# First cross attention: four heads of a tile summed into one 128x128 block, maxima spread by a selector matmul

**Profiler page.** The page is one execution under the profiler, slowest core; times in us unless marked ns, Lnnn a source line. Parts: engine busy times, 40 slices in busy tenths (PEclk is TensorE's granted clock), DMA queues, the critical chain, the costliest instruction groups (busy, mean ns, idle before and its releaser), DMA issues. The chain is left out here.

```text
span 740.9 us, 8513 instructions
## 1 busy us (share of the span) xinstructions
PE 606.7 (82%) x2933; PEld 359.2 (48%) x2933; DVE 474.0 (64%) x817; ACT 296.7 (40%) x502; POOL 84.2 (11%) x127
## 2 busy tenths in 40 slices
PE   3997889895756877799998888999999999775446
PEld 3443577773532433446666654455455445333225
DVE  2566555555677776744445287988988897717654
ACT  2243243532432211142222355776776766124320
POOL 1011212102033210100000110001001010002010
PEclk9999899997969888899999767999999999898555
DMA  8000000000020000202220200000000000000000
GB/s 306 4 0 0 1 1 0 0 1 0 1 86 1 1 1 1 74 15 78 78 65 0 61 1 0 1 0 1 0 1 0 1 0 1 0 0 1 0 0 29
DMA packets 11280, 15.07 MB, mean 20 GB/s; under 512 B 2800, under 2 KB 7664, under 8 KB 11120
## 3 DMA queue, kind: packets, MB, share of 16 engines
q1 hardware_dynamic: 11248, 14.65, 6.2%
HBM read 14.12 MB, written 0.52 MB: 20 GB/s over the span
## 5 line engine op out<-in xcount | busy, mean ns | idle before, releaser
L1289 POOL TENSOR_TENSOR l_rs<-l_var,nhalf 128x4 f32<-128x4 f32 x16 | 18.9, 1182 | 225.0 <-ACT l_var L1468 125.6
L1020 ACT ACTIVATE m_sg<-psum 128x512 f32<-128x512 f32 x32 | 19.0, 597 | 58.4 <-PE psum L1119 58.4
L1055 DVE TENSOR_TENSOR m_fT<-m_sg,psum 128x512 f32<-128x512 f32 x32 | 21.9, 687 | 32.0 <-ACT m_sg L1020 31.9
L859 ACT ACTIVATE x_eT<-psum 128x1024 f32<-128x1024 f32 x16 | 15.5, 1021 | 58.7 <-PE psum L891 58.7
L1118 PE MATMUL psum<-xT,m_wg 128*128 128x512 f32 x64 | 34.0, 614 | 1.4 <-DVE m_fT L1055 1.4
L808 DVE RECIPROCAL x_rden<-psum 128x512 f32<-128x512 f32 x8 | 26.9, 3356 | 12.8 <-PE psum L902 12.8
L1127 PEld LDWEIGHTS psum<-m_wd,m_fT 128*128 128x128 f32 x256 | 30.8, 192 | 6.7 <-issue 6.7
L1119 PE MATMUL psum<-xT,m_wu 128*128 128x512 f32 x64 | 33.4, 605 | 0.0
L1127 PE MATMUL psum<-m_wd,m_fT 128*128 (+1 forms) x256 | 30.9, 275 | 0.0
L1660 PE MATMUL psum<-l_xn,l_wf 128*128 128x512 f32 x64 | 29.4, 602 | 1.4 <-issue 1.2
L1432 ACT ACTIVATE l_q<-psum,l_ucol 128x512 f32<-128x512 f32 x24 | 16.3, 680 | 34.0 <-PE psum L1624 34.0
(11 more groups left out here) (321 smaller groups left out, 1426.3 us busy)
## 6 DMA issues: line engine op xcount, KB each, us to landing
l_wqkv<-in_lwqkv_dram SPq DMA_DIRECT2D x4, 384.0 KB, 3.7
m_wg<-in_mwg_dram SPq DMA_DIRECT2D x8, 128.0 KB, 2.3
m_wu<-in_mwu_dram SPq DMA_DIRECT2D x8, 128.0 KB, 2.6
m_wd<-in_mwd_dram SPq DMA_DIRECT2D x1, 1024.0 KB, 7.2
l_wf<-in_lwf_dram SPq DMA_DIRECT2D x4, 256.0 KB, 4.1
l_wm<-in_lwm_dram SPq DMA_DIRECT2D x4, 256.0 KB, 4.6
xres<-in_x_dram SPq DMA_DIRECT2D x1, 512.0 KB, 3.8
p_wkT<-in_pwkT_dram SPq DMA_DIRECT2D x1, 512.0 KB, 4.0
```

The source lines that it names most:

```text
L1055: dve.tensor_tensor(fT[:, j, n], sg[:, n % 2], psum[:, 2 + n % 2], ALU.mult).then_inc(fr, 1)
```

**Old kernel.**

- time, median of 3 runs: 738.18 us (737.23 to 742.25)
- the profiled execution: its own time, its span: 742.72 us, 740.9 us
- busy in the span: PE, VectorE (DVE), ScalarE (ACT), GpSimd (POOL): 606.7, 474.0, 296.7, 84.2 us
- the pipeline of the first cross attention: from 222.8 us (first scores) to 307 us
- its stretch from 244 to 286 us: PE, DVE, ACT busy, granted clock: 33.3, 31.5, 7.8 us of 42; 0.83

**Task.**

```python
def _L0_xattn_ref(q, k, v, Wq, bq, Wk, bk, Wv, bv, Wo, bo):   # q = layernorm(x), k = v = context
    H, D = 16, 8
    qh = (q @ Wq.T + bq).reshape(B, Nq, H, D).transpose(0, 2, 1, 3)
    kh = (k @ Wk.T + bk).reshape(B, Nkv, H, D).transpose(0, 2, 1, 3)
    vh = (v @ Wv.T + bv).reshape(B, Nkv, H, D).transpose(0, 2, 1, 3)
    attn = softmax(einsum('bhqd,bhkd->bhqk', qh, kh) * D ** -0.5, axis=-1)
    out = einsum('bhqk,bhkd->bhqd', attn, vh).transpose(0, 2, 1, 3).reshape(B, Nq, 128)
    return out @ Wo.T + bo
...
x = x + _L0_xattn_ref(_layernorm(x, axis=-1), ctx_1024, ctx_1024, ...)
```

**Patch.** A tile's four heads now share one 32-row block of a 128x128 result. The values of a head are read through a window into the zero-padded value tile that is shifted by 8 columns for each head, so that four accumulating matmuls put four heads side by side; `strip`, a row of zeros with 8 ones in it, does the same for the denominators. Reciprocal, division and the output projection are 128x128, the projection by the plain Wo. ScalarE copies the turned maxima to SBUF, and a selector (`minus`, -1 in the row of a head) spreads them in sixteen matmuls of 32x128 for a batch, where VectorE made `x_nm` and four matmuls of 32x512 with ones followed. The maxima are taken in two instructions for a batch rather than four, the turned maxima move to bank 3 and the values to bank 5, and the order of the pieces within a slot changes. Outside of this stage one load is exchanged (Wo as 128x128 for the padded 128x512), and the layout on the host with it.

```diff
@@ -732,27 +731,20 @@
 
         qT, kT = sb("x_qT", [P, NB * P]), S.x0kT
         vpad = sb("x_v", [P, NB, XH, XG * XD])
-        km, qm, nm = sb("x_km", [P, 2, XG, P]), sb("x_qm", [P, 2, XG, P]), sb("x_nm", [P, 2, XG, P])
-        mx = sb("x_max", [P, 2, 2 * XH])
+        km, qm = sb("x_km", [P, 2, XG, P]), sb("x_qm", [P, 2, XG, P])
+        mx, mxT, minus = sb("x_max", [P, 2, 2 * XH]), sb("x_maxT", [P, 2, P]), sb("x_minus", [P, XG, P])
+        strip = sb("x_strip", [P, (2 * XG - 1) * XD])
         eT = sb("x_eT", [P, 2, XT, XG, P])
-        rden, att = sb("x_rden", [P, 2, XT, P]), sb("x_att", [P, 2, XT, P])
+        rden, att = sb("x_rden", [P, 2, P]), sb("x_att", [P, 2, P])
         N = Norm(sem, "x")
         zeros, vps, vr, qps, qTr, xb = (sem(n) for n in (
             "x_zeros", "x_v_psum", "x_v", "x_q_psum", "x_qT", "x_x_bo"))
-        kmr, qmr, s_in, mxr, t_in, nmr, b_in, ex, d_in, rd, v_in, attr, y_in, y_out = (sem(n) for n in (
-            "xl_km", "xl_qm", "xl_s_psum", "xl_max", "xl_maxT", "xl_minus_max", "xl_sT_psum", "xl_eT", "xl_den_psum",
+        kmr, qmr, s_in, mxr, t_in, mtr, b_in, ex, d_in, rd, v_in, attr, y_in, y_out = (sem(n) for n in (
+            "xl_km", "xl_qm", "xl_s_psum", "xl_max", "xl_maxT_psum", "xl_maxT", "xl_sT_psum", "xl_eT", "xl_den_psum",
             "xl_rden", "xl_num_psum", "xl_att", "xl_y_psum", "xl_x"))
-        MAXT = 4
-        LAST = NB - 1
-
-        def den_bank(b):
-            return 4 if b == LAST else 0
-
-        def num_bank(b):
-            return 5 if b == LAST else 1
-
-        def out_bank(b):
-            return 6 if b == LAST else 2
+        SC, SCT = 0, 4
+        DEN, OUT, MAXT, NUM = 0, 1, 3, 5
+        SLOTS = NB + 3
 
         with nc.Block() as block:
             @block.sync
@@ -777,10 +769,14 @@
                     masked(qm, qT, b).then_inc(qmr, 1)
 
                 pool.memset(mx[:], 0.0).then_inc(zeros, 1)
+                pool.memset(strip[:, 0:(XG - 1) * XD], 0.0)
+                pool.memset(strip[:, (XG - 1) * XD:XG * XD], 1.0)
+                pool.memset(strip[:, XG * XD:], 0.0).then_inc(zeros, 1)
                 pool.wait_ge(S.kT_made, 2)
                 pool.wait_ge(S.in_x0, 16 * 10)
                 keys(0)
                 norm_pool(pool, S, N, EPS_OUTER)
+                pool.tensor_copy(minus[:], S.headmask[:, XG:2 * XG, None].broadcast_to([P, XG, P])).then_inc(zeros, 1)
                 keys(1)
                 queries(0)
                 for b in range(1, NB):
@@ -790,30 +786,23 @@
 
             @block.vector
             def _(dve):
-                def maximum(b, t):
-                    s = psum[:, t].rearrange("p (h n) -> p h n", h=XG)
-                    dve.wait_ge(s_in, XT * b + t + 1)
-                    dve.tensor_reduce(mx[:, b % 2, t * XG:(t + 1) * XG], s, AX.X, ALU.max).then_inc(mxr, 1)
-
-                def minus(b):
-                    dve.wait_ge(t_in, b + 1)
-                    if b > 1:
-                        dve.wait_ge(b_in, XT * (b - 1))
-                    dve.tensor_tensor(nm[:, b % 2], psum[:, MAXT, None, 0:P].broadcast_to([P, XG, P]),
-                                      S.headmask[:, XG:2 * XG, None].broadcast_to([P, XG, P]), ALU.mult).then_inc(nmr, 1)
+                def maximum(b, i):
+                    s = psum[:, SC + 2 * i:SC + 2 * i + 2].rearrange("p t (h n) -> p (t h) n", h=XG)
+                    dve.wait_ge(s_in, XT * (b + 1))
+                    dve.tensor_reduce(mx[:, b % 2, 2 * i * XG:(2 * i + 2) * XG], s, AX.X, ALU.max).then_inc(mxr, 1)
+
+                def invert(b):
+                    dve.wait_ge(d_in, XT * (b + 1))
+                    dve.reciprocal(rden[:, b % 2], psum[:, DEN, 0:P]).then_inc(rd, 1)
 
                 def divide(b):
-                    j = b % 2
-                    dve.wait_ge(d_in, b + 1)
-                    dve.reciprocal(rden[:, j].rearrange("p t n -> p (t n)"), psum[:, den_bank(b)]).then_inc(rd, 1)
                     dve.wait_ge(rd, b + 1)
-                    dve.wait_ge(v_in, b + 1)
-                    dve.tensor_tensor(att[:, j].rearrange("p t n -> p (t n)"), psum[:, num_bank(b)],
-                                      rden[:, j].rearrange("p t n -> p (t n)"), ALU.mult).then_inc(attr, 1)
+                    dve.wait_ge(v_in, XT * (b + 1))
+                    dve.tensor_tensor(att[:, b % 2], psum[:, NUM, 0:P], rden[:, b % 2], ALU.mult).then_inc(attr, 1)
 
                 def residual(b):
                     dve.wait_ge(y_in, b + 1)
-                    dve.tensor_tensor(xres[:, b], psum[:, out_bank(b), 0:D], xres[:, b], ALU.add).then_inc(y_out, 1)
+                    dve.tensor_tensor(xres[:, b], psum[:, OUT, 0:D], xres[:, b], ALU.add).then_inc(y_out, 1)
 
                 norm_vector(dve, S, N, xres, xhat)
                 dve.wait_ge(S.in_x0, 16 * 10)
@@ -824,20 +813,20 @@
                                       S.x0rows[:, 0, :].rearrange("p (o h d) -> p o h d", o=1, h=XH).broadcast_to([P, HB, XH, XD]),
                                       ALU.add).then_inc(vr, 1)
                 dve.wait_ge(N.hat, 2)
-                dve.wait_ge(zeros, 2)
-                for s in range(NB + 3):
+                dve.wait_ge(zeros, 4)
+                for s in range(SLOTS):
                     if s < NB:
-                        for t in range(XT):
-                            maximum(s, t)
+                        for i in range(2):
+                            maximum(s, i)
                     if s == 0:
                         dve.tensor_tensor(xres[:], xres[:], S.x0rows[:, 1, None, :].broadcast_to([P, NB, D]), ALU.add).then_inc(xb, 1)
                         dve.wait_ge(xb, 1)
                     if 0 <= s - 2 < NB:
-                        divide(s - 2)
+                        invert(s - 2)
                     if 0 <= s - 3 < NB:
                         residual(s - 3)
-                    if s < NB:
-                        minus(s)
+                    if 0 <= s - 2 < NB:
+                        divide(s - 2)
 
             @block.scalar
             def _(act):
@@ -851,14 +840,27 @@
                     act.wait_ge(qps, h + 1)
                     act.activation(qT[:, h * HALF:(h + 1) * HALF], psum[:, 6 + h], ACT.Identity, bias=S.x0cols[:, 0:1]).then_inc(qTr, 1)
 
-                for b in range(NB):
-                    for i in range(2):
-                        act.wait_ge(b_in, XT * b + 2 * i + 2)
-                        if b > 1:
-                            act.wait_ge(v_in, b - 1)
-                        act.activation(eT[:, b % 2, 2 * i:2 * i + 2].rearrange("p t g n -> p (t g n)"),
-                                       psum[:, 4 + 2 * i:6 + 2 * i].rearrange("p t n -> p (t n)"), ACT.Exp,
-                                       scale=float(XD) ** -0.5).then_inc(ex, 1)
+                def exp(b, i):
+                    act.wait_ge(b_in, XT * (b + 1))
+                    if b > 1:
+                        act.wait_ge(v_in, XT * (b - 1))
+                    act.activation(eT[:, b % 2, 2 * i:2 * i + 2].rearrange("p t g n -> p (t g n)"),
+                                   psum[:, SCT + 2 * i:SCT + 2 * i + 2].rearrange("p t n -> p (t n)"), ACT.Exp,
+                                   scale=float(XD) ** -0.5).then_inc(ex, 1)
+
+                def take_maxT(b):
+                    act.wait_ge(t_in, XT * (b + 1))
+                    if b > 1:
+                        act.wait_ge(b_in, XT * (b - 1))
+                    act.activation(mxT[:, b % 2], psum[:, MAXT, 0:P], ACT.Copy).then_inc(mtr, 1)
+
+                for s in range(NB + 1):
+                    if s:
+                        exp(s - 1, 0)
+                    if s < NB:
+                        take_maxT(s)
+                    if s:
+                        exp(s - 1, 1)
 
             @block.tensor
             def _(pe):
@@ -868,66 +870,75 @@
                 def scores(b):
                     pe.wait_ge(qTr, 1 + b // HB)
                     pe.wait_ge(kmr, b + 1)
+                    if b:
+                        pe.wait_ge(mtr, b)
                     if b > 2:
-                        pe.wait_ge(attr, b - 2)
+                        pe.wait_ge(rd, b - 2)
                     if b > 3:
                         pe.wait_ge(y_out, b - 3)
                     for t in range(XT):
-                        pe.matmul(psum[:, t], qT[rows(t), b * P:(b + 1) * P], km[rows(t), b % 2].rearrange("p g n -> p (g n)"),
+                        pe.matmul(psum[:, SC + t], qT[rows(t), b * P:(b + 1) * P], km[rows(t), b % 2].rearrange("p g n -> p (g n)"),
                                   start=True, stop=True).then_inc(s_in, 1)
 
                 def turned(b):
-                    j = b % 2
-                    pe.wait_ge(nmr, b + 1)
                     pe.wait_ge(qmr, b + 1)
+                    pe.wait_ge(mtr, b + 1)
                     if b:
                         pe.wait_ge(ex, 2 * b)
                     else:
+                        pe.wait_ge(N.xT, 2)
 ```

(94 more changed lines are left out.)

**Effect.** Run time went down by 4.3%.

The changed kernel takes 708.62 us (median; 706.35 to 710.02), the kernel before 740.11 us in the same comparison (737.23 to 742.25): a ratio of 0.9574, with a 95% interval of 0.9523 to 0.9625. The profiled execution took 706.35 us, its span is 704.3 us.

What follows compares the result with a forecast made beforehand. The prediction took a VectorE-TensorE loop to bound the stage at 10.05 us per batch, then TensorE at about 6.4 us. Six slots (21 us), tail (about 5) and first slots (2) made about 27 us: 711 us, between 703 and 721.

Steps and rivals of the forecast that it cites:

- A new batch starts every 10.05 us, and VectorE sets that period through TensorE's 2.2 us wait for the residual: Steady slots before: a VectorE-TensorE loop; scores wait 2.18 us for a residual addition behind a 3.36 us reciprocal.
- The matmuls behind the wait run at the slower clock: Steady slots before: TensorE idles, and the matmuls after the gap run slower; the scores take 1.64 us.
- TensorE then sets the period, at about 6.4 us: Changed steady slot: VectorE falls from about 8 to 3.9 us; TensorE's terms at the faster clock sum to about 6.4 us.
- Six slots lose 3.6 us each, 21 us: Pipeline of eight batches: six slots at 3.6 us give 21 us of the saving.
- The first slots lose 2 us: Start of the eight-batch pipeline: the first slots give 2 us of the saving.
- The tail loses about 5 us, with two more long reciprocals: Last scores to last output matmul's end (281.9 to 306.9): two long reciprocals and divisions go, outputs shorten, about 5 us.
- The three terms: Parts of the stage's saving: six slots 21 us, tail about 5 us, first slots 2 us; about 27 us forecast.
- The strongest case against it, 32 load-and-matmul pairs of the selector at 145 ns each, 4.6 us: Subtraction on TensorE: pairs not overlapping make the slot 9.9 us; with the slower clock besides, about 747 us.

**Why the prediction was right.**

The prediction was 711 us (703 to 721); measured were 708.62 us, 31.5 us faster than the kernel before where about 27 us were forecast. The main cause is the one it named. The reciprocal of the denominators shrinks from 512 to 128 columns, from 3.36 to 0.96 us, and it stood in a loop: scores, turned scores, denominators, reciprocal, division, residual, and then the scores of a later batch. With that shortening alone, the kernel before took 717.34 us (a ratio of 0.9656; the whole change has 0.9574), and its stage was 25.6 us shorter, where the whole change takes 31.9 us from it; with the long reciprocal alone put back, the changed kernel took 734.85 us, and its stage was 23.6 us longer.

Step by step:

- **A new batch starts every 10.05 us, and VectorE sets that period through TensorE's 2.2 us wait for the residual.** Right. With the short reciprocal alone the period is 6.29 us, TensorE never waits in the steady slots, and VectorE does.
- **The matmuls behind the wait run at the slower clock.** Right, and it is a part of the gain that can be measured by itself. With the wait filled by two unused 128x512 matmuls and nothing else changed, the period fell from 10.05 to 8.35 us, the granted clock of the steady stretch rose from 0.82 to 1.00 and the stage lost 10.2 us. Of the 4.57 us that a slot lost, 1.70 us are the clock; the short reciprocal brings these and 2.06 us more (6.29 us); cutting the projection to one matmul 0.34 us (5.95 us); the rest 0.47 us (5.48 us). The shares hold for this order of taking them.
- **TensorE then sets the period, at about 6.4 us.** Right in kind, too long by 0.9 us. The terms were lengths of blocks, and the blocks overlap: the seven lengths in the changed slot (1.14, 1.04, 1.07, 1.08, 0.40, 0.49, 1.08) make 6.30 us, while their starts lie 0.97, 0.85, 1.00, 0.90, 0.34, 0.41 and 1.01 us apart, 5.48 us in sum. The Trainium skill, "Perfetto Trace Analysis", section "Tensor Engine Instruction (MATMUL, LD_WEIGHTS)", says that the ends of TensorE's records are estimated rather than observed; these overlaps fit that, and starts are what adds up.
- **Six slots lose 3.6 us each, 21 us.** Mis-sized, with the new period of 5.48 us for 6.4: the six slots from the third scores to the last turned scores lost 25.6 us (58.90 to 33.33 us), 3.0 us in the third slot, 4.57 us in each of four steady ones, 4.3 us in the one behind the last scores.
- **The first slots lose 2 us.** They lost nothing: 10.81 us from the first to the third scores in both kernels, in both of which the third scores come behind work of ScalarE.
- **The tail loses about 5 us, with two more long reciprocals.** It lost 6.3 us, from the last turned scores to the next stage (15.42 to 9.11 us). The prediction sets the tail's start at the last scores; from there to the end of the last output 10.7 us went (24.75 to 14.06 us), but the slot behind the last scores lies in them, with the sixth of the eight long reciprocals, and the count has it among the six slots already. The three terms add up to 28 us, of which the prediction made 27. The slots were 4.6 us and the tail 1.3 us larger than forecast and the first slots 2 us smaller, so that the misses partly cancel.
- **The strongest case against it, 32 load-and-matmul pairs of the selector at 145 ns each, 4.6 us.** Did not happen: the 32 pairs take 1.07 us, 33 ns each. The Trainium skill, "TensorEngine Tiling (Array Packing)", section "Key Properties", says that different tiles of the array can load weights and multiply in parallel; the trace agrees with it, as the pairs go round the four groups of 32 rows, though no run has them in another order to show that this is the reason.

The spreading of the maxima by TensorE, which the title of the change also has, is worth nothing in a steady slot as such: alone it gave a ratio of 0.9894, but with the wait filled in both kernels the periods were 8.38 us with it and 8.35 us without, and the stages 74.5 and 75.0 us. The work it takes from VectorE (0.68 us) stands behind the residual there, beside the scores, and outside of the loop. The 6.6 us that it took from the stage alone are of two kinds. One steady slot of 8.38 us, and some matmuls at the two ends, kept the faster clock; why they did is open. And 2.3 us went in the slot behind the last scores, where the turned scores had waited for that work of VectorE, 2.68 us, and then waited for ScalarE's copy, 0.40 us. The new order of the pieces and the smaller division were not tried by themselves.

**What to carry to other kernels.**

Find the loop that closes from slot to slot and shorten the member that all the others wait for; a layout that packs the useful rows (8 of each 32 before, all of them after) leaves a quarter of the columns to an operation whose cost goes by columns (here 0.96 for 3.36 us). When TensorE waits for another engine and the matmuls behind the wait run at the slower clock, price the wait twice: fill it with unused work once, to see how much is the clock, before crediting any edit that happens to move it. Add up a TensorE slot by the starts of its blocks, not by their lengths, and say of the slot behind the last start whether it is counted in the loop or in the tail.

**What the hardware showed that was not expected.**

- A wait of 2.2 us of TensorE, in a slot of 10 us, was enough to lose the faster clock in every steady slot of the kernel before (0.82 granted). With the same wait in the kernel with the selector alone, the clock was kept in one steady slot (8.38 us) and lost in the next (10.08 us); in the changed kernel with the long reciprocal a slot of 7.69 us was followed by one of 9.36 us, behind waits of 2.15 and 2.14 us. Equal waits do not have equal effects. Waits of 0.26 us (the wait filled) and 0.44 us (the short reciprocal with one projection matmul) left the clock at 1.00.
- Two microseconds of useless matmuls in each of six slots made the kernel 1.6% faster (ratio 0.984, 0.9811 to 0.9869).
- The reciprocal on VectorE took 3.36 us for 512 columns and 0.96 us for 128, 6.25 ns for each further column (2.40 us over 384); a division by multiplication of 128x128 took 0.29 us and of 128x512 0.69 us.
